# A graph layer on one core: gate, normalisations and store of 42 of 49 node blocks in the unit rounds

## The diff under test

Twenty-one of the 24 unit rounds (the first three are left as they were) take a pair of blocks each, from block 4 to block 45, through the gate, the two normalisations and the store. The work of a pair is spread over the eight groups of a round: the gate's matmuls behind group 0, sigmoid and multiply by group 2, the transposes behind group 2 and the sum and its statistics in group 3, the inverse root in groups 4 and 5, ScalarE's normalisation in group 6, gain and residual in group 7, and the second normalisation and the store in the round after, the inverse roots of both normalisations together. The inverse root is computed on VectorE, by an integer seed and three Newton steps. Blocks 0 to 3 and 46 to 48 stay behind the edges. The residual's sum moves from GpSimd to VectorE. At run time VectorE looks whether a later group has a first node below the blocks already taken; in that case the pairs are computed again behind a second pass over the edges. Some semaphores are merged, which changes no order of work. The loop of unit rounds is written as two loops, of 3 and of 21 rounds.

```diff
+    PAIR_BLOCK = 4
+    PAIR_FIRST = 3
+    PAIRS = UNIT_ROUNDS - PAIR_FIRST
+    PAIR_STEPS = 18
+    LAST_STEPS = 14
+    NEWTON = 3
+    SEED = float(0x5f3759df)
+    REST_BLOCKS = ((0, PAIR_BLOCK), (PAIR_BLOCK + 2 * PAIRS, BLOCKS - PAIR_BLOCK - 2 * PAIRS))
...
+            def store_pair(p, n):
+
+                sp.wait_ge(pair_staged, n)
+                sp.dma_start(out_blocks[:, ds(p * 2 + (PAIR_BLOCK - 2), 2), :], out_stage).then_inc(pair_stored, 16)
...
-            pool.wait_ge(xb_set, STEPS)
-            with pool.Fori(0, STEPS) as i:
-                pool.wait_ge(scaled2, i + 1)
-                pool.tensor_tensor(steps(h_all, i), steps(h_all, i), steps(x_all, i), ALU.add).then_inc(y_set, 1)
...
+            def pair_gates(n):
+                act.wait_ge(pair_gate_psum, n)
+                act.activation(pair_gate, ps_tail[:, 0:2 * P], ACT.Sigmoid, bias=bg_col[:, 0:1]).then_inc(pair_gate_set, 1)
+
+            def norm(of, h, to, t):
+                return act.activation(to, h, ACT.Identity, bias=of["shift"][:, t:t + 1], scale=of["rstd"][:, t:t + 1])
+
+            def pair_out(n, stored_n):
+                act.wait_ge(pair_shift_set, n)
+                act.wait_ge(pair_stored, stored_n)
+                for t in range(2):
+                    last = norm(pair_norm, pair_y[:, t, :], out_stage[:, t, :], 2 + t)
+                last.then_inc(pair_staged, 1)
+
+            def norm_pair(n, stored_n):
+                pair_out(n, stored_n)
+                for t in range(2):
+                    last = norm(pair_norm, pair_h[:, t, :], pair_h[:, t, :], t)
+                last.then_inc(pair_normed, 1)
...
+                            if tail and k == 2:
+                                pair_gates(act.snap(r + 1, min_val=1, max_val=PAIRS))
+                            if tail and k == 6:
+                                norm_pair(act.snap(r + 1, min_val=1, max_val=PAIRS), act.snap(r * 16 + 16, min_val=16, max_val=16 * PAIRS))
...
+            pair_out(PAIRS + 1, 16 * (PAIRS + 1))
...
+            def gate_pair(p, n):
+                pe.wait_ge(pair_mixed, n)
+                for half, of in ((0, hT_all), (1, aggrT)):
+                    last = pe.matmul(ps_tail[:, 0:2 * P], wg_sb[:, half, :], pair_columns(of, p), start=(half == 0), stop=(half == 1))
+                last.then_inc(pair_gate_psum, 1)
+
+            def transpose_pair(n):
+                pe.wait_ge(pair_gated, n)
+                for t in range(2):
+                    last = pe.transpose(ps_tail[:, (2 + t) * P:(3 + t) * P], pair_gate[:, t * P:(t + 1) * P], ident[:, :])
+                last.then_inc(pair_T_psum, 1)
...
+                        if tail and k == 0:
+                            pe.wait_ge(aggr_set, at(-4))
+                            gate_pair(r, pe.snap(r + 1, min_val=1, max_val=PAIRS))
+                        if tail and k == 2:
+                            transpose_pair(pe.snap(r + 1, min_val=1, max_val=PAIRS))
...
+            def rest_gate(i, half, of):
+
+                n = REST_BLOCKS[i][1]
+                return pe.matmul(ps_rest_gate[i][:, 0:n * P], wg_sb[:, half, :], rest_columns(of, i), start=(half == 0), stop=(half == 1))
...
+            for i in range(2):
+                rest_gate(i, 0, hT_all)
+            pe.wait_ge(all_done, 1)
+            for i in range(2):
+                rest_gate(i, 1, aggrT).then_inc(gate_psum, 1)
...
+                        done_to = shifts[0:1, PAIR_BLOCK + 2:PAIR_BLOCK + 2 + 2 * PAIRS].rearrange("o (p i) -> o p i", i=2)[:, :, 0:1]
+                        dve.tensor_tensor(too_low[0:1, 0:n].rearrange("o (p k) -> o p k", k=SLOTS), first_bc[0:1, group:group + n].rearrange("o (p k) -> o p k", k=SLOTS),
+                                          done_to.to_broadcast([1, PAIRS, SLOTS]), ALU.is_lt)
+                        at_end = PAIR_BLOCK + 2 * PAIRS
+                        dve.tensor_scalar(too_low[0:1, n:GROUPS - group], first_bc[0:1, group + n:GROUPS], shifts[0:1, at_end:at_end + 1], None, ALU.is_lt).then_inc(flag_step, 1)
...
+            def block_stats(t, h, to, step):
+                for i in t:
+                    last = dve.bn_stats(stats[:, 0, i, :], h[:, i % 2, :])
+                last.then_inc(pair_step, 1)
+                dve.wait_ge(pair_step, step)
+                dve.sem_inc(norm_turn, 1)
+                for i in t:
+                    last = dve.bn_aggr(to[:, i, :], stats[:, 0, i, :])
+                last.then_inc(pair_step, 1)
+
+            def newton_begun(of, sem, step):
+                dve.tensor_scalar(of["var"], of["mv"][:, :, 1], EPS, None, ALU.add)
+                dve.tensor_scalar(of["w"], of["mv"][:, :, 1], EPS, -0.5, ALU.add, ALU.mult).then_inc(sem, 1)
+                dve.wait_ge(sem, step(1))
+                dve.tensor_scalar(of["seed"], of["var"].bitcast(i32), 1, None, ALU.arith_shift_right).then_inc(sem, 1)
+                dve.wait_ge(sem, step(2))
+                dve.tensor_scalar(of["rstd"].bitcast(i32), of["seed"], -1.0, SEED, ALU.mult, ALU.add).then_inc(sem, 1)
+
+            def newton_turns(of, sem, step, i0, i1):
+                for i in range(i0, i1):
+                    dve.wait_ge(sem, step(3 + 3 * i))
+                    dve.tensor_tensor(of["t"], of["rstd"], of["rstd"], ALU.mult).then_inc(sem, 1)
+                    dve.wait_ge(sem, step(4 + 3 * i))
+                    dve.tensor_tensor(of["t"], of["t"], of["w"], ALU.mult).then_inc(sem, 1)
+                    dve.wait_ge(sem, step(5 + 3 * i))
+                    dve.scalar_tensor_tensor(of["rstd"], of["t"], 1.5, of["rstd"], ALU.add, ALU.mult).then_inc(sem, 1)
+
+            def newton_shift(of, sem, step, done):
+                dve.wait_ge(sem, step(3 + 3 * NEWTON))
+                dve.scalar_tensor_tensor(of["shift"], of["mv"][:, :, 0], -1.0, of["rstd"], ALU.mult, ALU.mult).then_inc(done, 1)
+
+            def outer_stats(step):
+                block_stats((2, 3), pair_y, pair_norm["mv"], step(1))
+
+            def gated_pair(p, n):
+                dve.wait_ge(pair_gate_set, n)
+                dve.tensor_tensor(pair_gate, pair_gate, pair_columns(aggrT, p), ALU.mult).then_inc(pair_gated, 1)
+
+            def mix_pair(p, n, step):
+                dve.wait_ge(pair_T_psum, n)
+                dve.tensor_tensor(pair_h, pair_blocks(h_all, p), ps_tail[:, 2 * P:4 * P].rearrange("p (b f) -> p b f", f=D), ALU.add).then_inc(pair_mixed, 1)
+                dve.wait_ge(pair_mixed, n + 1)
+                dve.sem_inc(norm_turn, 1)
+                block_stats((0, 1), pair_h, pair_norm["mv"], step(3))
+
+            def newton_pair(part, step):
+                after = lambda c: step(4 + c)
+                if part == 0:
+                    dve.wait_ge(pair_step, step(4))
+                    newton_begun(pair_norm, pair_step, after)
+                    newton_turns(pair_norm, pair_step, after, 0, 1)
+                else:
+                    newton_turns(pair_norm, pair_step, after, 1, NEWTON)
+                    newton_shift(pair_norm, pair_step, after, pair_shift_set)
+
+            def scale_pair(p, n, step):
+                dve.wait_ge(pair_normed, n)
+                dve.tensor_tensor(pair_h, pair_h, pair_bc(g2_bc), ALU.mult).then_inc(pair_step, 1)
+                dve.wait_ge(pair_step, step(17))
+                dve.tensor_tensor(pair_y, pair_h, pair_blocks(x_all, p), ALU.add).then_inc(pair_step, 1)
+                dve.wait_ge(pair_step, step(18))
+                dve.sem_inc(norm_turn, 1)
+
+            def last_pair(step):
+                block_stats((2, 3), pair_y, pair_norm["mv"], step(1))
+                dve.wait_ge(pair_step, step(2))
+                after = lambda c: step(2 + c)
+                newton_begun(pair_norm, pair_step, after)
+                newton_turns(pair_norm, pair_step, after, 0, NEWTON)
+                newton_shift(pair_norm, pair_step, after, pair_shift_set)
...
+                            if tail:
+                                if k == 0:
+                                    outer_stats(step)
+                                if k == 2:
+                                    gated_pair(r, r + 1)
+                                if k == 3:
+                                    mix_pair(r, r + 1, step)
+                                if k == 4:
+                                    newton_pair(0, step)
+                                if k == 5:
+                                    newton_pair(1, step)
+                                if k == 7:
+                                    scale_pair(r, r + 1, step)
...
+            last_pair(lambda c: PAIRS * PAIR_STEPS + c)
...
-            def mix(i):
+            for i in range(2):
+                dve.wait_ge(gate_set, i + 1)
+                dve.tensor_tensor(rest_columns(gates, i), rest_columns(gates, i), rest_columns(aggrT, i), ALU.mult).then_inc(gated, 1)
+            for i, (b, n) in enumerate(REST_BLOCKS):
                 dve.wait_ge(gated_psum, i + 1)
```

(129 more changed lines are left out.)

269 lines of the change are left out of this document (133 added, 136 removed).

## What the kernel has to compute

```python
h = relu(_ln(x @ W1 + b1, g1, bt1))
h_src = h[row]
ef = concatenate([h_src, h[col]], axis=1)
edge_weights = sigmoid(relu(ef @ We1 + be1) @ We2 + be2)[:, 0]
aggr = segment_sum(edge_weights[:, None] * h_src, col, num_segments=n)
gate = sigmoid(concatenate([h, aggr], axis=-1) @ Wg + bg)
h_new = gate * aggr + (1.0 - gate) * h
out = _layernorm(x + _ln(h_new, g2, bt2))
```

## Where the time went without the edit

| | before |
|---|---|
| time, median of 3 | 1798.3 us |
| the profiled execution's own time | 1798.24 us |
| its span | 1796.4 us |
| busy: TensorE, VectorE, ScalarE, GpSimd | 73%, 73%, 42%, 70% |
| indirect gathers on GpSimd | 1280, 962 ns each, 1231.6 us |
| GpSimd's idle time ahead of the gathers | 422.3 us, of it 413.4 us issue |
| GpSimd's share of the chain that ended last | 47% |
| granted TensorE clock, mean | 0.876 |

### Its profile

One profiled execution on the slowest core, in us unless ns is written; L12 is line 12 of the kernel. 1 busy time (PEld: TensorE's weight loads), 2 busy tenths in 40 slices (PEclk: granted clock), 3 DMA queues, 4 the chain that ended last, 5 costly groups with the idle time before them and its releaser, 6 DMA issues.

```text
span 1796.4 us, 47922 instructions
## 1 busy us (share of the span) xinstructions
PE 1307.3 (73%) x12056; PEld 1128.1 (63%) x12057; DVE 1315.3 (73%) x6153; ACT 756.9 (42%) x2475; POOL 1265.6 (70%) x1311
## 2 busy tenths in 40 slices
PE   6757777777777775787777777787777777778760
PEld 6645555555555554777767776677667767677630
DVE  7888888988888885675666666666666666666678
ACT  5632232232232223454444444444445444444435
POOL 3277777777777777777777777777777777777602
PEclk9968888989988888898889989888998999988985
DMA  6765555555565555666666666666666566665602
GB/s 169 214 185 153 150 153 152 153 152 152 150 155 151 149 148 149 197 192 178 184 191 178 179 177 190 180 178 179 178 189 180 176 179 179 193 178 177 170 6 72
DMA packets 223507, 297.21 MB, mean 165 GB/s; under 512 B 46838, under 2 KB 169418, under 8 KB 223278
## 3 DMA queue, kind: packets, MB, share of 16 engines
q0 software_dynamic: 61440, 167.85, 32.8%
q1 hardware_dynamic: 161040, 128.62, 25.5%
q10 hardware_dynamic: 992, 0.33, 0.1%
HBM read 280.48 MB, written 15.51 MB: 165 GB/s over the span
## 4 chain that ended last, share of the span: by engine, by line
POOL 47%; issue 20%; DVE 19%; PE 6%; DMA 3%; DVEq 2%; ACT 1%; POOLq 1%; SPq 0%; ACTq 0%
POOL region L826 47%; DVE relu_dot L511 2%; DVE psum L506 2%; PE psum L526 2%; DMA region<-node_table,idx_stage 2%; DVE parts L543 1%; DVE stats L1302 1%; PE psum L501 1%; DVE parts L542 1%; DVEq L1451 1%; DVE h_all L1318 1%; DVE onehotT L485 1%; DVE rank L1488 1%; DMA idx_stage<-src_idx 1%; DVE xT L1486 1%
## 5 line engine op out<-in xcount | busy, mean ns | idle before, releaser
L826 POOL DMA_INDIRECT region<-node_table,idx_stage x1280 | 1231.6, 962 | 422.3 <-issue 413.4
L516 ACT ACTIVATE weight<-score,be_bc 128x4 f32<-128x4 f32 x321 | 95.5, 297 | 867.3 <-DVE relu_dot L511 857.8
L526 PE MATMUL psum<-weighted,region 128*128 128x128 f32 x2576 | 403.5, 306 | 3.3 <-ACT weighted L520 3.3
L506 DVE TENSOR_TENSOR psum<-psum,region 128x512 f32<-128x512 f32 x321 | 222.8, 694 | 223.9 <-SPq L684 221.1
L520 ACT ACTIVATE weighted<-psum,weight 128x128 f32<-128x128 bf16 x1284 | 367.0, 368 | 30.0 <-PE psum L489 14.3
L526 PEld LDWEIGHTS psum<-weighted,region 128*128 128x128 f32 x2576 | 359.2, 216 | 3.5 <-ACT weighted L520 3.5
L501 PE MATMUL psum<-b_window,onehotT 128*128 128x128 bf16 x3840 | 308.8, 238 | 37.4 <-DVE onehotT L485 37.4
L583 PE MATMUL psum<-parts 128*128 128x128 f32 x784 | 145.6, 313 | 219.1 <-DVE parts L577 217.0
L511 DVE SCALAR_TENSOR_TENSOR relu_dot<-psum,we_bc 128x128 bf16<-128x128 f32 x1284 | 296.7, 287 | 11.0
L501 PEld LDWEIGHTS psum<-b_window,onehotT 128*128 128x128 bf16 x3840 | 263.1, 108 | 44.8 <-DVE onehotT L485 42.1
L583 PEld LDWEIGHTS psum<-parts 128*128 128x128 f32 x784 | 112.3, 207 | 242.0 <-issue 233.6
(11 more groups left out here) (156 smaller groups left out, 1313.0 us busy)
## 6 DMA issues: line engine op xcount, KB each, us to landing
node_bc<-node_rows SPq DMA_DIRECT2D x323, 128.0 KB
b_window<-b_table SPq DMA_DIRECT2D x323, 96.0 KB
parts<-slot_rows SPq DMA_DIRECT2D x50, 512.0 KB, 5.1
region<-node_table,idx_stage POOLq DMA_INDIRECT x1280
parts<-node_table SPq DMA_DIRECT2D x50, 128.0 KB
b_table<-parts SPq DMA_DIRECT2D x7, 672.0 KB, 6.2
node_table<-h_all SPq DMA_DIRECT2D x7, 448.0 KB, 3.4
node_table<-aggrT SPq DMA_DIRECT2D x7, 448.0 KB, 3.0
```

Source lines behind the costliest of these rows:

```text
L506: return eng.tensor_tensor(ps_z[i], ps_z[i], ring_a(slot), ALU.add)
L526: last = eng.matmul(ps_sum, ring[:, slot * TILES + t, D:2 * D], weighted[:, i, t, :], start=(t == 0), stop=(t == TILES - 1))
L826: pool.indirect_dma_start(out=ring[:, k * TILES + t, :], out_offset=None, in_=table[:, :], in_offset=bass.IndirectOffsetOnAxis(ap=idx_stag ...
```

## Forecast, written ahead of the run

GpSimd's gathers were taken to pace the unit rounds, with nothing overlapping behind the last sum. A tail of about 24 us in place of 84, with 2 us ahead, gains about 58: 1798.3 - 58 = 1740 us, range 1730 to 1761.

## Measured

Run time went down by 3.0%.

The changed kernel takes 1744.12 us (median of 4 runs, 1743.34 to 1746.58) against 1798.37 us (median of 4), a ratio of 0.9704 with a 95% interval of 0.9683 to 0.9725: 54.3 us faster. The profiled span went from 1796.4 to 1742.0 us.

A forecast was written before the change was run, and what follows sets the result against it.

The forecast's parts named there:

- The main cause: Behind the last group's sum at 1711.91 us nothing overlaps for 84 us; moving pairs into GpSimd-paced rounds gains about 58 us.
- The size of the tail: After the last sum: seven blocks' work of 19.6 us plus 4.2 us from last store's issue, about 24 us against 84.
- The terms for statistics: In the tail, for the seven last blocks: statistics and aggregation twice, 4 us.
- two inverse roots of small operations: In the tail, for the seven last blocks: Newton steps twice, 13 x 0.2 x 2 = 5.2 us.
- the gate of the seven last blocks: In the tail: gate matmuls, sigmoid, multiply, transpose and add, an estimated 4.5 us.
- The seam, from the last gather to the last sum: Ahead of the last group: the last pair's Newton steps stay on the path, about 2 us.
- The reason for free rounds: Unit rounds: about 5.5 us more VectorE work per 40.5 us round fits its 35% idle time; no slower rounds expected.
- VectorE's busy share: Unit rounds: rises from 65% to about 79%, below the 86% at which GpSimd held its pace.
- the 86% of the sort rounds: Sort rounds before the change: VectorE busy 171 us of 200 while GpSimd still issued 158 or 159 gathers.
- The way to the other side: Unit rounds: new engine waits stall VectorE, gathers stop, each round loses over 3 us, about 1814 us; chance of slower 0.04.

## Review

### Why the forecast of 1740 us held, and which of its steps didn't

**The main cause, as forecast.** 42 of 49 blocks left a stretch in which nothing overlapped and went into rounds that GpSimd's gathers pace. From the last edge sum to the end it was 84.5 us and is 26.7 us, and the rounds took next to nothing back: 158 or 159 gathers per 200 us before, after, and with the pair work left out altogether. With that work left out the kernel took 1738.9 us against 1744.1, so the work of 42 blocks costs about 5 us in all, most of it between the last gather and the last sum.

**The size of the tail: 24 us forecast, 26.7 measured.** The terms for statistics (4 us) and for two inverse roots of small operations (5.2 us forecast, 5.4 measured) held. The mis-sized term is the gate of the seven last blocks, from matmuls to sum, set at 4.5 us and measured at 7.5 us. The first 2.65 us of it pass before a matmul on the last sums starts: TensorE is still at the gate's four matmuls on h, which take 3.2 us. Its granted clock was 0.50, the 1.2 GHz level, from 1710 to 1715 us and 0.63 from 1715 to 1720 us. With the last pair's work moved behind the last score those four took 2.2 us, the clock was 0.98, close to the 2.4 GHz level, from 1710 to 1715 us, and the gate's stretch took 6.25 us. There TensorE waited 1.5 us for another thing that the forecast left out: VectorE reads into a register, behind the last sum, whether the pairs have to be computed again. TensorE had idled 5.7 us ahead of the last group's matmuls in the changed kernel and 1.8 us in the other. The changed kernel's idle time began at 1707.3 us, and its clock was 0.51 already from 1705 to 1710 us, so these rows don't show that the idle time was what it fell for.

**The seam, from the last gather to the last sum: 2 us more forecast, 4.7 measured.** The forecast counted the last pair's Newton steps alone. In program order they, two register reads, a second normalisation on ScalarE and its wait for the store of the pair before all stand ahead of the last group's score and weighting. The last gather landed at 1704.8 us and VectorE used it at 1709.2 us, 1.34 us of that behind the two reads. With the last pair moved behind the last score, the way from gather to sum shrank from 15.9 to 12.6 us and the kernel took 1740.2 us.

**The reason for free rounds was wrong, though the rounds were free.** That they were is in part luck. The forecast set VectorE's busy share (about 79% forecast, 76 to 78% measured) against the 86% of the sort rounds and took the rest for reserve. With nine more Newton steps in each round, 5.4 us of small operations, the busy share was 82%, and yet the kernel took 1788.9 us, with 151 gathers per 200 us. A better measure was VectorE's wait for gathers between 900 and 1690 us: 172 us before, 11.5 us after. Of the 160.8 us that went, about half is work: VectorE's busy time rose by 88.5 us. The other part, 79.5 us, stands idle ahead of the addition of a group's sums, 97 times 0.7 to 1.2 us. A register read of about 0.6 us comes just before that addition, behind the pair work's semaphore waits. In one such place it ran from 1030.5 to 1031.1 us and the addition started at 1031.39 us; the kernel before made the same read while VectorE was still computing. With the nine extra steps kept and the read ahead of them the kernel took 1746.8 us, with 159 gathers per 200 us at a busy share of 88%. The Trainium skill ("DMA: Bandwidth & Descriptors", latency and other measured facts) gives such a `tensor_load` a floor of about 600 ns. The load's own row here has a median of 305 ns (155 loads from 900 to 1690 us), and it is about 0.6 us only with the register operations around it.

**The way to the other side** was named rightly as stalls that use up VectorE's idle time, but the change stayed just short of it, with 11.5 us of wait left in 790 us. The kernel with nine more Newton steps lost 2.1 us a round.

**What wasn't the cause.** Newton's steps in the rounds: with the square root on ScalarE there the kernel took 1745.0 us. The higher granted clock in the rounds (0.96 to 0.97 after, 0.91 before): without the pair work it was 0.87 to 0.91 at the same number of gathers.

### What to carry to other kernels

Where one engine's steady stream paces a long loop, move the serial end of the kernel into the loop, and look at how long the other engines wait for that stream, not at their busy shares alone. A wait near zero says that the order of work as written has no room left; it doesn't say that the pace is lost (it was 0.7 us in the kernel with nine more Newton steps and the register read ahead of them, which kept the pace). Put register reads ahead of chains of small dependent operations: behind them 97 of 155 reads between 900 and 1690 us showed as idle time. At the seam between loop and tail keep the last item of the moved work, and its register reads, out of the way of the last item of the stream, so that the chain that ends last doesn't stand in line.

### What the runs showed of the hardware

- Small dependent VectorE operations on 128x4 tiles take 0.16 us and start every 0.20 us; on 128x7 tiles they take 0.17 us and start every 0.20 us too. Two without a wait between them started 0.08 us apart (the first two of an inverse root, at 1034.19 and 1034.26 us).
- A change of ScalarE's table took 1.28 us and in one round the next activation started 0.01 to 0.08 us after it. The Trainium skill ("ScalarE: Activation LUTs", what ACT_TABLE_LOAD costs) adds a drain of about 1.38 us to the load of 1.28 us. In this trace no such gap follows; over all the pair rounds from 900 to 1690 us it is at most 0.18 us.
- TensorE's granted clock in the unit rounds rose from about 0.91 to 0.96 with the pair work, fell back without it, and was 0.91 to 0.93 with the square root on ScalarE and with twelve Newton steps in place of three. These are means between the 1.2 GHz level (0.5) and the 2.4 GHz level (1). What raises it wasn't found. The gathers per 200 us don't go with it: 158 or 159 at 0.87 as at 0.97.
- With twelve Newton steps a round in place of three, and the register read behind them, SyncE waited 402.4 us for sums between 900 and 1690 us, and GpSimd 33.2 us for the index lists whose loads stand behind these waits in SyncE's program. In the changed kernel SyncE waited 29.1 us for sums, and no wait of GpSimd for the lists is seen.
